# A graph layer's node update on one core: a PSUM ring of six banks instead of four and two, the sources of a group in one visit, one scalar unit moved from VectorE to GpSimd, one more component summed by TensorE

**Trace summary.** How to read it: one execution, slowest core, us unless ns; L and a number is a source line. 1 busy time by engine, 2 the same in 40 slices (tenths; PEclk the granted TensorE clock), 3 DMA queues, 4 the chain that set the end, 5 groups by cost and what they waited for, 6 DMA issues and landing times.

```text
span 6070.4 us, 124987 instructions
## 1 busy us (share of the span) xinstructions
PE 5698.8 (94%) x41800; PEld 2745.4 (45%) x41800; DVE 5559.2 (92%) x8328; ACT 2639.8 (43%) x4401; POOL 5550.2 (91%) x2729
## 2 busy tenths in 40 slices
PE   4999999999689999999999999999999999999998
PEld 4998898989623333333333333333333333333332
DVE  4887887878589999999999999999999999999998
ACT  3555555555333434343434343434343343434343
POOL 4888888888689999999999999999999999999998
PEclk7999999999899999999999999999999999999999
DMA  8666666666577777777787878787877777777775
GB/s 284 137 123 125 119 124 123 125 120 124 94 172 163 165 165 163 166 162 168 160 170 157 172 157 171 157 172 156 172 158 169 159 170 159 169 162 167 163 164 108
DMA packets 512855, 943.14 MB, mean 155 GB/s; under 512 B 234704, under 2 KB 397888, under 8 KB 494972
## 3 DMA queue, kind: packets, MB, share of 16 engines
q1 hardware_dynamic: 296300, 811.97, 59.1%
q0 software_dynamic: 216400, 129.70, 13.6%
HBM read 745.55 MB, written 226.52 MB: 160 GB/s over the span
## 4 chain that ended last, share of the span: by engine, by line
PE 41%; issue 16%; DVE 13%; ACT 1%; DVEq 1%; DMA 0%; SPq 0%; ACTq 0%; POOL 0%; POOLq 0%
PE U L1099 14%; PE U L1115 13%; DVE P L1046 10%; PE ring L1075 7%; DVE VP L1046 3%; PE prep L1161 2%; PE U L1104 2%; PE prep L1162 1%; ACT u L1012 1%; PE prep L1063 1%; PE prep L1065 1%; DMA v_more<-sum_vectors 0%; PE U L1147 0%; DVEq L1022 0%; DVEq L800 0%
## 5 line engine op out<-in xcount | busy, mean ns | idle before, releaser
L901 POOL TENSOR_TENSOR G<-s_a,s_more 128x1000 f32<-128x1000 f32 x1200 | 2777.3, 2343 | 31.7 <-DMA s_more<-sum_scalars 31.7
L1046 DVE TENSOR_TENSOR P<-ring,v_ba 128x3000 f32<-128x3000 f32 x800 | 2587.1, 3275 | 46.7 <-PE ring L1075 46.7
L1099 PE MATMUL U<-P,sum_w 128*32 128x500 f32 x9600 | 1454.7, 584 | 82.2 <-DVE P L1046 82.2
L1147 PE MATMUL U<-VP,w_vv 128*32 128x500 f32 x3200 | 1446.1, 584 | 0.0
L1046 DVE TENSOR_TENSOR VP<-ring,v_ba 128x2000 f32<-128x2000 f32 (+1 forms) x800 | 1335.3, 1711 | 55.8 <-ACT ring L976 55.8
L1115 PE MATMUL U<-G,w_ss 128*32 128x500 f32 x9600 | 1224.4, 586 | 0.0
L976 ACT ACTIVATE ring<-v_more 128x1000 f32<-128x1000 f32 x600 | 478.2, 797 | 1639.7 <-DVE P L1046 1581.4
L359 POOL DMA_INDIRECT agg<-total,to_i x400 | 812.9, 2032 | 184.7 <-issue 125.2
L1075 PE MATMUL ring<-s_a,w_u 64*128 64x500 f32 x1600 | 882.8, 632 | 21.0 <-DVE VP L1046 21.0
L1075 PE MATMUL ring<-s_b,w_u 64*128 64x500 f32 x1600 | 882.8, 632 | 0.0
L1099 PEld LDWEIGHTS U<-P,sum_w 128*32 128x32 f32 x9600 | 364.9, 109 | 1016.5 <-issue 694.9
(11 more groups left out here) (80 smaller groups left out, 7382.4 us busy)
## 6 DMA issues: line engine op xcount, KB each, us to landing
v_more<-sum_vectors SPq DMA_DIRECT2D x400, 562.5 KB, 11.7
s_a<-h_scalars SPq DMA_DIRECT2D x100, 1000.0 KB, 11.1
v_ba<-h_vectors SPq DMA_DIRECT2D x200, 375.0 KB, 6.4
v_ba<-sum_vectors SPq DMA_DIRECT2D x400, 187.5 KB, 5.2
s_more<-sum_scalars SPq DMA_DIRECT2D x600, 125.0 KB, 7.1
sum_vectors<-st SPq DMA_DIRECT2D x600, 62.5 KB, 1.7
agg<-zeros POOLq DMA_DIRECT2D x25, 1262.5 KB, 36.8
xn<-x SPq DMA_DIRECT2D x100, 312.5 KB
```

Of the source, the lines that this page charges most:

```text
L901: nc.gpsimd.tensor_tensor(G[g % NB][:, :, :], s_a[u][:, j0:j0 + JG, :], s_more[:, k - 1, :].unsqueeze(1).broadcast_to((128, JG, T)), ALU.m ...
L1046: nc.vector.tensor_tensor(out, banks(n).unsqueeze(2).broadcast_to((128, end - first, repeats, T)), b, ALU.mult).then_inc(made, 1)
L1099: return nc.tensor.matmul(to, w, moving, start=False, stop=(at == stops[g] and end))
L1147: ins = nc.tensor.matmul(to, w[:, V * half:V * half + V], moving, start=(n == first_ride and not half), stop=(n == last_ride))
```

**Starting point.**

| What | us |
|---|---|
| Median of three runs | 6073.23 (6072.55 to 6073.62) |
| The profiled execution's own time | 6072.24 |
| Its span from first to last instruction | 6070.4 |
| TensorE busy, of the span | 5698.8 (94%) |
| VectorE busy | 5559.2 (92%) |
| GpSimd busy | 5550.2 (91%) |
| ScalarE busy | 2639.8 (43%) |
| Mean granted TensorE clock | 0.977 of full speed |
| One GpSimd product `G` (L901) | 2.343, 1200 of them |
| One GpSimd addition, second of a full three (L916) | 2.340, 200 of them |

**Computes.**

```python
a0, a1 = agg[:, :64], agg[:, 64:].reshape(n, 32, 3)
xs, xv = node_features[:, :64], node_features[:, 64:].reshape(n, 32, 3)
u0 = einsum('nu,nv,uvw->nw', xs, a0, Wu_ss) * INV64 + einsum('nui,nvi,uvw->nw', xv, a1, Wu_vv) * (INV_SQRT3 * INV32)
u1 = einsum('nu,nvi,uvw->nwi', xs, a1, Wu_sv) * INV_SQRT2048 + einsum('nui,nv,uvw->nwi', xv, a0, Wu_vs) * INV_SQRT2048
u0 = u0 + xs @ Lu_s * INV8
u1 = u1 + einsum('nui,uw->nwi', xv, Lu_v) * INV_SQRT32
return x + (node_features + concatenate([u0, u1.reshape(n, 96)]))    # for all 50000 nodes
```

**Change tried.** The four banks of `ring` and the two of `prep` become one ring of six, used in pairs. `prep`'s two tasks take pairs of the ring in between. The sources of both `svs` chunks of a group are made in one visit, and the linear term and the way back of the last tile move to other places. The last group's `ss` chunk goes from VectorE to GpSimd (19 chunks and 13 `G` products). Of group 1 too, GpSimd adds two components and TensorE sums the third.

```diff
-SS_SIZES = (2, 2, 2, 2)
+SS_SIZES = (2, 2, 2, 0)
...
-    ring = ctx.enter_context(nc.psum_tensor("ring", [128, 4, 512], F32))
-    prep = ctx.enter_context(nc.psum_tensor("prep", [128, 2, 512], F32))
+    ring = ctx.enter_context(nc.psum_tensor("ring", [128, 6, 512], F32))
...
-    BANKS = [(0, 2), (2, 3), (3, 4), (0, 2), (2, 4)]
-    FREED = [2, 2, 3, 3, 2]
+    PLACE = [0, 5, 10, 14]
+    BACK_BANK, TURN_BANK = 2 * (4 % 3), 2 * (9 % 3)
+    bank_range = {}
+    for i in range(KV):
+        a, b, c, d = (2 * ((PLACE[i] + q) % 3) for q in range(4))
+        bank_range[vv_first[i]], bank_range[vv_first[i] + 1] = (a, a + 2), (b, b + 1)
+        if SS_SIZES[i]:
+            bank_range[vv_first[i] + 2] = (b + 1, b + 2)
+        bank_range[even_at[i]], bank_range[odd_at[i]] = (c, c + 2), (d, d + 2)
+    vv_freed = [filled_last[3] - NCH, even_at[0], even_at[1], filled_last[2]]
+    rest_freed = [even_at[3] - NCH, odd_at[0], odd_at[1], even_at[2]]
...
-    order_g = ["g", "g", "v", "g", "g", "g", "x", "v", "g", "g", "g", "v", "g", "g", "g", "v", "g"]
-    G_AFTER = [1, 2, 5, 6, 7, 9, 10, 12, 13, 14, 16, 18]
-    V_AFTER = [3, 8, 13, 19]
-    TWO_PARTS = [2, 3]
-    W_AFTER = {2: 11, 3: 18}
+    order_g = ["g", "g", "v", "g", "g", "g", "x", "v", "g", "g", "g", "v", "g", "g", "g", "v", "g", "g"]
+    G_AFTER = [1, 2, 5, 6, 7, 9, 10, 11, 13, 14, 15, 17, 18]
+    V_AFTER = [3, 8, 13, 18]
+    TWO_PARTS = [1, 2, 3]
+    W_AFTER = {1: 6, 2: 12, 3: 17}
...
-    BACK, FINISH = 0, 7
+    FINISH, LIN = 5, 1
...
-        def sources(t, u, n):
-            k = chunks[n][1]
-            if not (is0(t) and n < 3):
-                pe.wait_ge(made, t * NCH + n - FREED[n % GROUP] + 1)
-            first = BANKS[n % GROUP][0]
-            for side, frm in enumerate((s_a[u][0:S, 0, :], s_b[u][S:2 * S, :])):
-                ins = nc.tensor.matmul(ring[:, first + side, 0:T], w_u[S * side:S * side + S, 128 * k:128 * k + 128],
-                                       frm, start=True, stop=True).then_inc(source_ready, 1)
+        def sources(t, u, i, last):
+            pe.wait_ge(made, t * NCH + vv_first[i] + 1)
+            if i == 1 and not is0(t):
+                pe.wait_ge(out_made, t)
+            if i == 2 and not last:
+                pe.wait_ge(st_ready, t + 2)
+            for k, n in ((2 * i, even_at[i]), (2 * i + 1, odd_at[i])):
+                first = bank_range[n][0]
+                for side, frm in enumerate((s_a[u][0:S, 0, :], s_b[u][S:2 * S, :])):
+                    nc.tensor.matmul(ring[:, first + side, 0:T], w_u[S * side:S * side + S, 128 * k:128 * k + 128],
+                                     frm, start=True, stop=True).then_inc(source_ready, 1)
...
         def body(t, u, last):
             pe.wait_ge(h_ready, (t + 1) * COPIES)
             pe.wait_ge(s_in[u], (t - u) * 16 + 32)
-            sources(t, u, 3)
+            sources(t, u, 0, last)
             if not is0(t):
-                pe.wait_ge(u0_out, t)
+                pe.wait_ge(made, t * NCH + filled_last[0] + 1)
                 pe.sem_inc(passed_pe, 1)
-                pe.wait_ge(u1_out, t)
-                pe.sem_inc(passed_pe, 1)
-            accumulate(t, 0, u, None)
-            at = 1
-            sources(t, u, 4)
+                back(t - 1)
+            at = 0
             for n in range(NCH):
-                if n and n % GROUP == 0:
-                    sources(t, u, n + 3)
-                if n > GROUP and n % GROUP == 2:
-                    sources(t, u, n + 2)
+                if n in vv_first[1:]:
+                    sources(t, u, vv_first.index(n), last)
+                if n == vv_first[LIN]:
+                    pe.sem_inc(passed_pe, 1)
+                    accumulate(t, at, u, None)
+                    at += 1
...
-                if n == BACK and not is0(t):
-                    back(t - 1)
```

More of the change, by code:

```diff
@@ L730, in nodes @@
     ss_size = {ch: size for ch, size in zip(ss, SS_SIZES)}
-    GROUP = 5
     chunks = []
     for i in range(KV):
-        chunks += [("vv", i, 0), ("vv", i, 2), ss[i], ("svs", 2 * i, 0), ("svs", 2 * i + 1, 0)]
+        chunks += ([("vv", i, 0), ("vv", i, 2)] + ([ss[i]] if SS_SIZES[i] else [])
+                   + [("svs", 2 * i, 0), ("svs", 2 * i + 1, 0)])
     NCH = len(chunks)
-    BANKS = [(0, 2), (2, 3), (3, 4), (0, 2), (2, 4)]
-    FREED = [2, 2, 3, 3, 2]
+    vv_first = [chunks.index(("vv", i, 0)) for i in range(KV)]
+    svs_at = [chunks.index(("svs", k, 0)) for k in range(KW)]
+    even_at = [svs_at[2 * i] for i in range(KV)]
+    odd_at = [svs_at[2 * i + 1] for i in range(KV)]
+    filled_last = [n - 1 for n in even_at]
+    PLACE = [0, 5, 10, 14]
[9 more added lines that the diff above has]
+    rest_freed = [even_at[3] - NCH, odd_at[0], odd_at[1], even_at[2]]
+    freed_by = {}
+    for i in range(KV):
+        freed_by[vv_first[i]] = vv_freed[i]
+        for n in range(vv_first[i] + 1, even_at[i]):
+            freed_by[n] = rest_freed[i]
     def banks(n):
-        first, end = BANKS[n % GROUP]
+        first, end = bank_range[n]
         return ring[:, first:end, 0:T]
@@ L746, in nodes @@
     NCP, NSP = c_before[NCH], NCH - c_before[NCH]
-    assert NPC % NP == 0
     last_vv = max(n for n, ch in enumerate(chunks) if ch[0] == "vv")
@@ L791, in nodes @@
     TURN = 7
-    DOUBLE = {13: [0], 14: [1, 2], 18: [3], 19: [4]}
+    DOUBLE = {13: [0], 14: [1, 2], 17: [3], 18: [4]}
     TAKE_SUMS = 10
-    BACK, FINISH = 0, 7
+    FINISH, LIN = 5, 1
     def tiles(eng, body):
@@ L895, in products @@
             k, j0 = chunks_g[g]
-            pool.wait_ge(s_more_in[k - 1], t * 32 + 32)
+            if k == 0:
+                pool.wait_ge(s_in[u], (t - u) * 16 + 32)
+                by = s_b[u][:, :]
+            else:
+                pool.wait_ge(s_more_in[k - 1], t * 32 + 32)
+                by = s_more[:, k - 1, :]
             if g == 0:
@@ L902, in products @@
                 G[g % NB][:, :, :], s_a[u][:, j0:j0 + JG, :],
-                s_more[:, k - 1, :].unsqueeze(1).broadcast_to((128, JG, T)), ALU.mult).then_inc(made_g, 1)
+                by.unsqueeze(1).broadcast_to((128, JG, T)), ALU.mult).then_inc(made_g, 1)
         def add_components(t, k):
@@ L945, in take_sums @@
                 act.wait_ge(st_stored, t * ST_STORES)
-            nc.scalar.activation(st[:, 0, :], prep[:, 0, 0:T], ACT.Copy)
-            nc.scalar.activation(st[0:D - 128, 1, :], prep[0:D - 128, 1, 0:T], ACT.Copy).then_inc(st_ready, 1)
+            nc.scalar.activation(st[:, 0, :], ring[:, TURN_BANK, 0:T], ACT.Copy)
+            nc.scalar.activation(st[0:D - 128, 1, :], ring[0:D - 128, TURN_BANK + 1, 0:T],
+                                 ACT.Copy).then_inc(st_ready, 1)
         def double(t, u, i):
@@ L961, in fill @@
             kind, k, c = chunks[n]
-            if not (is0(t) and n < 3):
-                act.wait_ge(made, t * NCH + n - FREED[n % GROUP] + 1)
+            if not (is0(t) and freed_by[n] < 0):
+                act.wait_ge(made, t * NCH + freed_by[n] + 1)
             if kind == "ss" and k == 0:
@@ L981, in finish @@
                 act.wait_ge(stored[u], (t - u) * 8)
-            nc.scalar.activation(Y[u][:, :, :], prep[0:R, :, :].rearrange("p b (h f) -> p (b h) f", h=2)[:, :, 0:D],
-                                 ACT.Copy).then_inc(out_made, 1)
+            frm = ring[0:R, BACK_BANK:BACK_BANK + 2, :].rearrange("p b (h f) -> p (b h) f", h=2)
+            nc.scalar.activation(Y[u][:, :, :], frm[:, :, 0:D], ACT.Copy).then_inc(out_made, 1)
         take_sums(0)
@@ L1018, in _ @@
     def _(dve):
+        reuse = []
+        for n in range(NCH):
+            m = p_before[n]
+            same = [q for q in range(-NPC, m) if (q + NPC if q < 0 else q) % NP == m % NP]
+            reuse.append(max(same))
         def product(t, u, n):
@@ L1035, in product @@
             else:
-                if not (is0(t) and p_before[n] < NP):
-                    dve.wait_ge(taken, t * NPC + p_before[n] - NP + 1)
+                if not (is0(t) and reuse[n] < 0):
+                    dve.wait_ge(taken, t * NPC + reuse[n] + 1)
                 if kind == "ss":
@@ L1059, in turn_sums @@
             pe.wait_ge(a_in, t * 16 + 16)
-            if not (isinstance(t, int) and t < 2):
-                pe.wait_ge(out_made, t - 1)
             for i in range(SUB):
-                nc.tensor.transpose(prep[:, 0, R * i:R * i + R], A[:, i, 0:128], ident[0:R, 0:R])
+                nc.tensor.transpose(ring[:, TURN_BANK, R * i:R * i + R], A[:, i, 0:128], ident[0:R, 0:R])
             for i in range(SUB):
-                ins = nc.tensor.transpose(prep[0:D - 128, 1, R * i:R * i + R], A[:, i, 128:D], ident[0:R, 0:R])
+                ins = nc.tensor.transpose(ring[0:D - 128, TURN_BANK + 1, R * i:R * i + R], A[:, i, 128:D],
+                                          ident[0:R, 0:R])
             ins.then_inc(sums_turned, 1)
-        def sources(t, u, n):
-            k = chunks[n][1]
-            if not (is0(t) and n < 3):
```

(54 more changed lines are left out.)

**Outcome.** Change in run time: +4.4%.

The kernel after takes 6341.49 us (6335.59 to 6345.92), against 6072.89 us before in the same comparison: a ratio of 1.0439, 95% interval 1.0426 to 1.0452. It is 269 us slower. The profiled execution has a span of 6333.6 us, the granted TensorE clock in the node phase is 1.00 as before, and all of the loss lies in that phase: a tile takes 46.3 us where it took 43.6.

A forecast was written before the change was run, and what follows sets the result against it. Three engines near their limit, at 41.9 to 42.2 us a tile, were taken as the bound; with about 0.3 us for handovers, 42.5 us a tile, 1.1 us less, 110 us over 100 tiles: 5964 us (5930 to 6020, 8 in 10).

The forecast's parts named there:

- TensorE: one more set of 0.84 us, four visits fewer at 0.33 us each, in all 42.1 us: Second phase, per tile: 42.55 us without waits, plus 8 records (0.84 us), less 1.3 us for four fewer source visits: 42.1 us.
- VectorE loses 1.19 us and comes to 41.9 us: Second phase, per tile: VectorE, busy 43.1 us, loses one scalar product of 1.19 us, leaving 41.9 us.
- GpSimd trades a product for an addition and stays at 42.2 us: Second phase, per tile: one product of 2.34 us gained, one addition of 2.34 us lost; 42.2 us becomes the highest floor.
- About 0.3 us for handovers: Added per tile to floors of 41.9 to 42.2 us, for a later scalar unit and both sources in one visit: 42.5 us.
- the loop that sets the end: Second phase: TensorE from a tile's last product to the next tile's sources, then VectorE, sets the end; no separate size given.
- The six-bank ring lets ScalarE fill earlier, worth nothing: In the second phase, the six-bank ring lets ScalarE fill earlier; priced at nothing.
- The strongest way to the other side: visits that save nothing and waits that stay, 6155 us: Second phase: merged visits save nothing, TensorE's waits stay, 44.4 us a tile, near 6155 us; slower by over 0.2%: chance 0.07.

**Why the prediction was wrong.**

The kernel after is 269 us slower than the kernel before, 6341.49 us against 6072.89. The main cause of the slowdown is a buffer collision that the 13th GpSimd product brings. Three buffers take turns by number, so the last product of a tile (12) and the first of the next (0) share one, and GpSimd stands 3.04 us a tile until TensorE has taken the last. With a fourth buffer for the 13th product alone the kernel took 6123.17 us in place of 6341.49, and with the 13th on the second of the three buffers 6122.03: 218 us hang on the collision.

The prediction was 5964 us, from the work of each engine in a tile (three floors of 41.9 to 42.2 us) and 0.3 us a tile for handovers. A visit is one stretch of TensorE's two or four matmuls that fill the ring with sources; a tile had eight and has four. Point by point:

- *TensorE: one more set of 0.84 us, four visits fewer at 0.33 us each, in all 42.1 us.* Held. A merged visit takes 1.88 us for two of 1.04; with the fourth buffer TensorE waits 1.99 us in a tile of 44.10, which leaves 42.1 us of work. The ring and the visits alone made the kernel faster, 6034.10 us against 6074.29.
- *VectorE loses 1.19 us and comes to 41.9 us.* Nearly. Records of neighbouring products overlap, and starts are 1.11 us apart around such a product; VectorE was busy 42.1 us a tile in the kernels that have the shift and not the collision.
- *GpSimd trades a product for an addition and stays at 42.2 us.* Held as work: 91.1% of 46.29 us is 42.2 us. But that a product more changes the turns of the buffers was not looked at. The step was right on what GpSimd does, and put its wait at nothing, which was 3.04 us a tile.
- *About 0.3 us for handovers.* This is the step that failed. It was a guess laid on top of the highest floor, and no wait was followed around the turn of a tile. The prediction named the loop that sets the end (TensorE from the last product of a tile to the sources of the next, VectorE from there) and the scalar unit that now stands behind the last product, but did not add that loop up for the new order. A tile measured 46.29 us, 4.1 us above the highest floor of 42.2: 2.2 us of that went with the collision, and 1.9 us were left in a loop of 44.1 us, which after one move was one of 43.6 us.
- *The six-bank ring lets ScalarE fill earlier, worth nothing.* Held: VectorE's waits list none for ScalarE's copies in the node phase, before or after.
- *The strongest way to the other side: visits that save nothing and waits that stay, 6155 us.* Wrong in mechanism. The visits did save, and the slowdown came from a wait that did not exist before.

How 3 us of one engine's wait reach the end: GpSimd starts late (4004.14 us), its additions for the first group end at 4013.45, TensorE waits 1.17 us for them and so reaches its second visit to the sources at 4016.97. VectorE waits 1.34 us for those and 1.46 and 0.67 us at the next two visits, and makes its last product late, behind which TensorE takes product 12 and lets GpSimd go (4050.43). It is a closed loop through all three engines: 9.4 us of GpSimd up to the addition, 27.6 us of TensorE up to the fourth visit, 6.5 us of VectorE, 2.8 us of TensorE up to the end of product 12, together 46.3 us.

Taking the wait of 3.04 us away gave back only 2.2 us a tile. What held then was a loop of two engines: TensorE's work from the last product of a tile up to a visit to the sources, and VectorE's products behind that visit. Through the fourth visit it was 37.55 plus 6.5 us. The last group has no scalar product on VectorE any more, so TensorE has one contraction less behind this visit and one more behind the tile's last product. It runs dry behind the visit for 1.60 and 0.39 us, where with the ring and the visits alone it was 0.83 and 0.39 us. With the fourth buffer kept, one contraction of 0.84 us moved behind the fourth visit gave 56 us, until the loop through the third visit (27.2 plus 16.4 us) took over; a second moved there gave nothing; one moved behind the third visit gave 81 us, to 5985.28 us. That is 21 us from the predicted time and inside its range: with the collision and the order of TensorE mended, the sum of work held. It does not make the forecast right, as that kernel has a buffer and three places of contractions that the change did not have.

In sum: ring and visits alone 40 us faster; the two shifts of work, in the order in which the change put them, 89 us slower than that; the collision 218 us on top. What part of the 89 us belongs to the moved scalar product and what to the added component was not tried apart. The traces let it be estimated. Between the last product of a tile and the fourth visit, TensorE has 16 records more with both shifts than with the ring and the visits alone: 8 of the added component and 8 of the 13th product, 0.84 us each. Without both the loop of 44.1 us would be 42.4 us, below VectorE's 43.1; with either alone it would be 43.3 us, next to the 43.2 us of the tile with the ring and the visits alone. By this estimate, which no run tested, it takes the two together to lose most of the 89 us.

The Trainium skill, Perfetto Trace Analysis, Optimization Strategy, says that the same gap repeating on the engine that should be saturated can mean a lack of buffers for the next tile. The traces agree: a gap of 3.03 to 3.06 us in each tile, and gone with a fourth buffer. They also show a way without more memory, the other order of three.

**What to carry to other kernels.**

Where an unrolled body uses rotating buffers by number, count the uses of a round before changing them: if they are no longer a multiple of the buffers, the last use of a round and the first of the next can fall on the same one, and the producer waits for the consumer at the turn, 3.04 us a tile here. Another order of the same buffers can be enough to undo it. With several engines near their limit a sum of work per engine is only a floor; add up each closed loop (work of one engine up to a handover, work of the next behind it), and place units of work behind the handover where the engine would else run dry. Taking work out of one loop is worth nothing while another loop is the longest: the second contraction moved behind the fourth visit gave 0.4 us in 6067.

**What the runs showed of the hardware.**

The mean length of a record can rise while its cost hardly does: GpSimd's products went from 2343 to 2466 ns by the mean of one, while the engine's busy time stayed at 42.2 us a tile, as neighbouring records overlap. And in the kernel with a fourth buffer and three contractions moved, TensorE, VectorE and GpSimd were busy 98.5, 98.6 and 98.6% of the same millisecond, at a granted TensorE clock of 1.00 throughout, so its tile of 42.72 us is about 0.6 us above the work of each.
